# Where the key rows of the edges are made, and when SyncE asks for the first weights, in a graph and mixture-of-experts kernel

## What was changed

All nine groups of key rows are made in the prologue. They go through five banks of PSUM in turn, so a group from the sixth on waits until ScalarE has copied out the group five before it. Between the fifth and the sixth group stand 18 of the matmuls that nobody reads, where 40 stood behind the fifth. The units no longer make key rows, and ScalarE copies groups 3 to 8 in the prologue. The wait ahead of the first expert unit is on all nine copies, through the same constant. Apart from that, SyncE no longer waits for src and dst before it asks for the graph weight and the experts behind it.

```diff
         KEYS = (EC + 3) // 4
         FROM, GROUP = 22, 4
-        FIRST_KEYS = 5
+        FIRST_KEYS = 9
 
         def key_bank(g):
 
-            return (1, 6, 7, 2, 3)[g] if g < FIRST_KEYS else 3
+            return (1, 6, 7, 2, 3)[g % 5]
...
             sp.dma_start(xcur[:, 1, :], x[P:2 * P, :]).then_inc(s_x1, 16)
-            sp.wait_ge(s_edges, 32)
             sp.dma_start(w0_sb, w0.rearrange("(p k) o -> p k o", k=K)).then_inc(s_w0, 16)
...
             def key_rows(g):
-                if g > FIRST_KEYS:
-                    pe.wait_ge(s_keyrow_sb, g)
+                if g >= 5:
+                    pe.wait_ge(s_keyrow_sb, g - 4)
...
             pe.wait_ge(s_key, 2)
-            for g in range(FIRST_KEYS):
+            for g in range(5):
                 key_rows(g)
-            for _ in range(40):
+            for _ in range(18):
                 mm(ps[:, 0, 0:N], identb[:, :], iota_n[:, :], start=True, stop=True)
+            for g in range(5, FIRST_KEYS):
+                key_rows(g)
             pe.wait_ge(s_sel, 1)
```

## What the kernel has to compute

```python
x = x + L0_gnn(layernorm(x), edge_index, weight, bias)       # adj @ (x @ weight), adj from src, dst
x = x + L0_ffn(layernorm(x), gate_w, gate_b, w1, w3, w2)     # top 8 of 64 experts, 512 -> 256 -> 512
x = x + L1_gnn(layernorm(x), bases, w_comp, h_bias, edge_weight1, src, dst, edge_type_32)
x = x + L1_ffn(layernorm(x), W)                              # one of 8 matrices by the first feature

def L1_gnn(x, bases, w_comp, h_bias, norm, src, dst, etype):
    weight = einsum('rb,bio->rio', w_comp, bases)
    msg = einsum('ni,rio->rno', x, weight)[etype, src] * norm
    return segment_sum(msg, dst, num_segments=n_nodes) + h_bias
```

## The kernel as it stood

| what | value |
|---|---|
| time, median of 3 runs | 400.24 us (399.26 to 402.28) |
| the profiled execution: its own time, its span | 402.03 us, 400.3 us |
| busy share: TensorE, VectorE, ScalarE, GpSimd | 93%, 46%, 32%, 36% |
| GB/s moved, in ten slices of 10 us from the start | 194, 392, 400, 410, 409, 363, 320, 376, 357, 380 |
| GB/s moved, from 100 to 130 us | 414, 408, 409 |
| DMA share of the chain that ended last | 9%, and SyncE's issuing 17% |
| ScalarE's copies of key rows 0 to 2, and 3 to 4, in the prologue | start at 35.82 us and 39.08 us, 1.55 and 1.07 us |
| ScalarE's copy of the first gathered nodes | starts at 44.33 us |
| first matmul behind the selection of experts | 41.25 us |
| TensorE's first expert product | 46.07 to 51.35 us |

### Profiler output for the unedited kernel

The page is one execution under the profiler, slowest core; times in us unless marked ns, Lnnn a source line. Parts: engine busy times, 40 slices in busy tenths (PEclk is TensorE's granted clock), DMA queues, the critical chain, the costliest instruction groups (busy, mean ns, idle before and its releaser), DMA issues.

```text
span 400.3 us, 7565 instructions
## 1 busy us (share of the span) xinstructions
PE 371.7 (93%) x2651; PEld 213.2 (53%) x2652; DVE 182.3 (46%) x506; ACT 127.7 (32%) x219; POOL 144.5 (36%) x256
## 2 busy tenths in 40 slices
PE   3989799999999999969979999959989999999896
PEld 3649354554448445514534554434358888885542
DVE  6968826534232232302312233221178987626742
ACT  4617232221121122202302221111175754432471
POOL 7703778989004544555455455500100000000000
PEclk9999899999998999969989999987999999999999
DMA  6999999999999999999999999999978993410001
GB/s 194 392 400 410 409 363 320 376 357 380 414 408 409 402 402 395 401 402 401 403 398 404 395 403 399 402 404 411 382 327 323 411 407 122 152 56 0 2 2 52
DMA packets 42212, 130.99 MB, mean 327 GB/s; under 512 B 10626, under 2 KB 10626, under 8 KB 41540
## 3 DMA queue, kind: packets, MB, share of 16 engines
q1 hardware_dynamic: 34564, 125.33, 80.2%
q0 software_dynamic: 6528, 4.48, 4.8%
q10 hardware_dynamic: 1088, 0.76, 0.8%
HBM read 125.68 MB, written 4.87 MB: 326 GB/s over the span
## 4 chain that ended last, share of the span: by engine, by line
PE 57%; SPq 17%; DMA 9%; DVE 9%; issue 4%; ACT 3%; ACTq 0%; DVEq 0%
PE ps L1424 15%; DMA ring<-in_L_ffn_w_dram 9%; PE ps L1438 6%; SPq L350 5%; PE ps L1373 5%; PE ps L1375 5%; PE ps L1374 5%; PE ps L1384 4%; SPq L344 4%; PE ps L1731 4%; PE ps L1448 3%; SPq L368 3%; SPq L342 3%; PE ps L1281 1%; PE ps L1714 1%
## 5 line engine op out<-in xcount | busy, mean ns | idle before, releaser
L1424 PE MATMUL ps<-ring,pair_arena 128*64 128x512 f32 (+1 forms) x512 | 100.0, 664 | 9.8 <-DMA ring<-in_L_ffn_w_dram 9.8
L1424 PEld LDWEIGHTS ps<-ring,pair_arena 128*64 128x64 f32 (+1 forms) x512 | 28.3, 135 | 68.0 <-issue 67.9
L1019 DVE SCALAR_TENSOR_TENSOR pair_arena<-ps,slot_weight,pair_arena 128x256 f32<-128x256 f32 x26 | 12.6, 484 | 105.7 <-ACT pair_arena L637 105.6
L527 POOL DMA_INDIRECT cell_table<-csum_now,idx_now x34 | 53.2, 1566 | 9.3 <-issue 9.3
L637 ACT ACTIVATE pair_arena<-ps 128x256 f32<-128x256 f32 x26 | 10.0, 385 | 128.0 <-PE ps L1424 128.0
L1438 PE MATMUL ps<-ring,pair_arena 128*64 128x512 f32 (+1 forms) x248 | 45.9, 598 | 0.0
L1384 PEld LDWEIGHTS ps<-pair_arena 128*128 128x128 bf16 x600 | 35.2, 116 | 15.7 <-issue 15.6
L1384 PE MATMUL ps<-pair_arena 128*128 128x128 bf16 x600 | 38.9, 222 | 0.0
L486 POOL DMA_INDIRECT coef<-in_L_gnn_w_comp_dram,rel_i x34 | 33.1, 974 | 11.0 <-issue 9.8
L997 DVE TENSOR_TENSOR split_arena<-ps,split_arena 128x512 fp32r<-128x512 f32 x25 | 17.3, 691 | 34.3 <-ACT split_arena L632 34.3
L1448 PE MATMUL ps<-split_arena 128*128 128x512 f32 x100 | 30.1, 423 | 1.8 <-ACT pair_arena L661 1.0
(11 more groups left out here) (343 smaller groups left out, 562.5 us busy)
## 6 DMA issues: line engine op xcount, KB each, us to landing
ring<-in_L_ffn_w_dram SPq DMA_DIRECT2D x192, 512.0 KB, 13.8
ring<-in_L_gnn_bases_dram SPq DMA_DIRECT2D x16, 512.0 KB, 10.5
ring<-in_L_ffn_W_dram SPq DMA_DIRECT2D x16, 512.0 KB, 9.7
cell_table<-prologue_constants SPq DMA_DIRECT2D x8, 512.0 KB
areg<-cell_table POOLq DMA_DIRECT2D x1, 2048.0 KB, 9.4
extra<-cell_table POOLq DMA_DIRECT2D x1, 2048.0 KB, 13.5
extra<-in_L_ffn_w_dram SPq DMA_DIRECT2D x3, 512.0 KB, 15.3
pair_arena<-in_L_gnn_weight_dram SPq DMA_DIRECT2D x1, 1024.0 KB, 7.5
```

The costliest lines, as they stand in the source:

```text
L527: gp.indirect_dma_start(out=tables[odd], out_offset=bass.IndirectOffsetOnAxis(ap=idx_now[:, odd:odd + 1], axis=0), in_=csum_now[:, odd], i ...
L1424: last = mm(ps[rows, 2, :], xg[:, k, rows], w13.rearrange("p (a k m) -> p a k m", a=2, k=K)[:, :, k, :], start=k == 0, stop=k == K - 1)
```

## Expected

TensorE was taken to pace the kernel to about 93 us, then the weight stream until the last experts. 400.24 - 1.5 (key rows) + 0.3 (earlier request) = 399.0 us, range 396.8 to 401.4.

## Measured

Run time stayed within half a per cent, down by 0.45%.

The changed kernel takes 398.68 us, the median of 13 runs (397.05 to 400.48); beside it the kernel before took 400.86 us (13 runs, 399.22 to 402.62). The ratio is 0.9955, with a 95% interval of 0.9937 to 0.9973, so it is faster by about 1.8 us (1.1 to 2.5 us); the medians stand 2.2 us apart.

The account below looks back on a forecast made before the run.

Parts of the forecast that it names:

- 0.3 us more for the earlier request: At the kernel's start: the graph weight moves beside the targets of the edges; an estimated cost of 0.3 us, no gain.
- The size of the step in the units: Expert units 1 to 4: a full group of key rows costs 0.43 us, three and a half groups about 1.5 us.
- The stream passed the step on: Before 93 us, whatever TensorE frees earlier lets the weight stream fill its gaps; the end moves by the same amount.
- The prologue took the four groups without a cost: Prologue: four groups replace 22 filler matmuls, TensorE ready before 41.25 us, ScalarE's copies end near 42.3 us; no cost.
- The rival to the forecast: Kernel's start: targets land 1.9 us late, up to 3.5 us, giving 400.6 to 402.2 us; no separate chance given.

## Review

### Why the prediction was right

The prediction was 399.0 us (396.8 to 401.4), from 400.24 us of before, 1.5 us less for the key rows that leave the expert units and 0.3 us more for the earlier request. Measured were 398.68 us, and a gain of 1.8 us (1.1 to 2.5) where the sum has 1.2. That the two times lie 0.3 us apart is in part luck: the kernel before took 400.86 us beside the changed one, and the same sum from there gives 399.7 us.

The main cause of the gain is that 28 matmuls, 4 groups of key rows of which the last is a half one, left expert units 1 to 4 (steps of two experts), where TensorE's time decides when buffers of weights come free. With the key rows moved and SyncE's request left as it was, the kernel took 399.18 us beside 400.56 us of before (ratio 0.9972, 0.9956 to 0.9989). With matmuls of the same shape and number put back into these units, read by nobody, it took 399.98 us (0.9990, 0.9970 to 1.0010), so no gain is left that the runs can tell.

1. **The size of the step in the units was right.** The prediction subtracted a unit without key rows from one with them, 8.66 - 8.23 = 0.43 us, rather than take the 0.55 us for which a group's matmuls stand in the chain, and came to 1.5 us for three and a half groups. The traces show 35.95 us from the first product of unit 1 to that of unit 5 with this TensorE work in the units, and 34.34 us without: 1.61 us. It is a little over the sum because the first of the four units gained the whole 0.55 us: from its product to the next it took 10.18 us before and 9.63 us after. In the others 0.12 us came back, as the 24 matmuls behind the key rows (line 1384) took 1.34 us there and take 1.46 us without them.

2. **The stream passed the step on.** It was said that the weights are the limit behind about 93 us, so that what is freed earlier lets the stream of weights fill its gaps and moves the end. Both traces show the freeing: SyncE asked for the next weights at 67.80, 76.46 and 85.12 us before and at 65.59, 73.83 and 82.06 us after, each time 0.2 us behind the end of a first product. They show the gaps as well: from 60 to 93 us 355 GB/s were moved before and 379 after, 375 with the key rows alone moved, but 354 with the request alone moved and 355 with the unread matmuls put back; from 93 to 130 us it was 401 to 405 in all six kernels. The window of before and then of after (us, then busy us and count of TensorE, its weight loads, VectorE, ScalarE and GpSimd, then the granted clock, the DMA share and GB/s):

```profile
60.00:93.00 33.00, 32.04 (x260) 16.68 (x258) 16.02 (x55) 8.47 (x20) 30.40 (x47) 1.00 0.96 355
```

```profile
60.00:93.00 33.00, 32.38 (x238) 15.53 (x239) 15.79 (x55) 7.04 (x17) 31.35 (x50) 1.00 1.01 379
```

   From the product of unit 5 to the last product of four experts that waited for weights it is 269.49 - 89.80 = 179.7 us before and 266.25 - 86.53 = 179.7 us after; in the other four kernels it was 180.3 to 180.7 us. That before and after agree to 0.1 us is chance, then, but the spread of 1.0 us is less than the step of 1.61 us. Six full groups of such unread matmuls put into six units behind that point, 48 matmuls and 3.7 us of TensorE, gave 398.88 us, a ratio to before of 0.9962 (0.9944 to 0.9979), where the change has 0.9955 (0.9937 to 0.9973). The price of TensorE work depends on the stage it stands in: in this kernel three and a half groups early cost about what the change gains, and six late nothing that could be measured.

3. **The prologue took the four groups without a cost.** They were expected ahead of the selection at 41.25 us. TensorE's timeline of the changed kernel, 33 to 50 us, shows the groups six to eight, the ninth, and the first matmul behind the selection:

```profile
37.47 1.50 PE L1319 MATMUL ps<-identb,prologue_constants 128*128 128x128 bf16 x24
39.45 0.40 PE L1319 MATMUL ps<-identb,prologue_constants 128*128 128x128 bf16 x4 [0.48 <-ACT areg L594]
40.99 0.20 PE L1362 MATMUL ps<-sel,prologue_constants 128*128 128x64 bf16 x1 [1.14 <-DVE sel L915]
```

   The ninth waits 0.48 us for a copy, and TensorE is still 1.14 us early. ScalarE's timeline has the last six copies in one row and its next work behind it:

```profile
38.82 2.80 ACT L594 COPY areg<-ps 128x512 f32<-128x512 f32 x6
44.05 0.59 ACT L619 COPY pair_arena<-ps 128x512 f32<-128x512 f32 x1 [2.43 <-PE ps L1398]
```

   They end at 41.62 us, where 42.3 us was estimated, and 2.43 us lie between them and the next copy.

4. **The earlier request neither gave nor cost what can be measured; the 0.3 us of cost in the sum was not found.** Alone it took 400.24 us beside 400.56 us (0.9990, 0.9969 to 1.0012). This is the term of the sum that was too high; a cost of 0.3 us would still lie inside that interval, but no line of the chain of waits shows one. The rival to the forecast was that the small rows of the edges would wait among those of the weights and the targets land 1.9 us late or more. What was feared does happen, but to the transfers behind the edges: the relation numbers landed after 8.5 us in place of 3.2, the gate weight after 7.2 in place of 3.5, a bias after 12.9 in place of 7.0. The sources and targets of the edges were asked for at 0.79 and 1.24 us, before the graph weight at 1.71 us, and the targets landed after 3.3 us as before. The Trainium skill, "DMA: Bandwidth & Descriptors", section "Queues, rings and completion order", says that each DMA engine takes turns between the queues that have work for it, a packet at a time; the longer landings agree with that, and no run here shows the turns themselves. None of the late inputs is on the path: the gathers of coefficients began 5.35 us later, and no line of the chain is one of them or waits for one.

5. **The profiled executions alone would have misled.** Their spans differ by 5.1 us and the medians by 2.2 us. The 5.1 us are these: unit 1 starts 1.66 us earlier, the key rows give 1.61 us, the last product that waited for weights is 2.63 us shorter, and against these stands a wait for weights of 0.78 us at 279.05 us, which only the changed kernel has. The first and the third are in the main TensorE's clock behind waits. First, the product of unit 0 took 5.35 us in the trace of before, at a granted clock of 0.70 from 45.7 to 51.4 us, and 3.65 us after, at 1.00; in both, TensorE had waited 1.57 us for VectorE just before. With the request alone moved, and the prologue of before, it also took 3.65 us. Second, the last product that waited for weights. The timelines of before, of the changed kernel and of the kernel with only the key rows moved, in this order, 135 to 300 us:

```profile
269.49 6.27 PE L1424 MATMUL ps<-ring,pair_arena 128*32 128x512 f32 x32 [4.01 <-DMA ring<-in_L_ffn_w_dram]
```

```profile
266.25 3.64 PE L1425 MATMUL ps<-ring,pair_arena 128*32 128x512 f32 x32 [1.81 <-DMA ring<-in_L_ffn_w_dram]
```

```profile
267.20 3.64 PE L1426 MATMUL ps<-ring,pair_arena 128*32 128x512 f32 x32 [2.59 <-DMA ring<-in_L_ffn_w_dram]
```

   The granted clock from 266 to 276 us was 0.66 before and 1.00 after, which is this window of the trace of before, and then of after (columns as under point 2):

```profile
266.00:276.00 10.00, 6.51 (x34) 1.80 (x36) 0.05 (x1) 0.18 (x1) 0.00 (x0) 0.66 1.03 415
```

```profile
266.00:276.00 10.00, 9.75 (x82) 4.62 (x84) 1.92 (x5) 1.83 (x4) 0.00 (x0) 1.00 1.03 412
```

   The work of these products was not changed. One thing is left unexplained: the product of unit 1 starts at 52.43 us with the key rows alone moved and at 52.42 us with the request alone moved, but at 52.10 to 52.19 us in the changed kernel and the two built on it. The 0.25 us are there by 13.8 us: the first matmul behind the first 30 of the adjacency count (13.75 us with the request alone moved, 13.76 with the key rows alone) starts at 13.43 to 13.53 us in these three, and VectorE's first one-hot row at 6.89 to 6.97 us in place of 7.04 and 7.12. They are below what the times of the runs can tell.

### What to carry to other kernels

Price a piece of work by the stage that it stands in: subtract a step without it from a step with it, and then ask whether the limit behind that stage passes the difference on. Here, work taken from the steps that free buffers ahead of a saturated stream moved the end by about its size, and the same work put where the engine already waits for the stream cost nothing that could be measured. When a change should give half a per cent, judge it by the medians of many runs and by distances between like points of the two traces, and not by the spans of two profiled executions.

### What the runs showed of the hardware

After a wait for weights, a product of four experts took anything from 3.64 to 6.48 us in these six traces, and the length of the wait does not tell which: 5.34 us behind 2.05 us of idle time and 6.27 us behind 4.01 us before, 6.48 us behind 3.15 us and 3.64 us behind 1.81 us after the change, and 3.64 us behind 3.02 us with the request alone moved, where it was 5.02 us behind 3.50 us. At a granted clock of 1.00 it takes 3.64 us. So behind each of the three such waits the lower of the engine's two clocks (1.2 and 2.4 GHz) cost up to 2.8 us or nothing; the traces are one execution each, of six kernels. Among the runs of the changed kernel the mean granted clock goes from 0.970 in the two longest (399.97 and 400.48 us) to 0.981 to 0.987 in the three shortest (397.05 to 397.74 us). With the request alone moved time and clock don't go together (398.38 us at 0.981, 401.38 us at 0.987), so the clock is not shown to be the whole of the spread. The Trainium skill, "TensorE: Matmul & The Clock Gate", section "What's actually happening", says that in its first matmuls the same kernel can show different numbers of slow ones from run to run. No run here shows that for a kernel's start; what differs here stands behind waits in the middle.
